# A decoder layer on eight cores: merged score calls, first weights in two halves on two queues, spread buffers cleared by GpSimd, new orders

### Which function is being tuned?

```python
# x, ctx: (32, 128, 256) float32
qkv = x @ w_qkv.T                        # 16 heads of 16
q, k = rms_norm(q), rms_norm(k)
attn = softmax(einsum('bhnd,bhmd->bhnm', q, k) * scale)
y = attn @ v
Vn = v / maximum(norm(v), NORM_EPS)
y = y - sum(y * Vn, -1) * Vn
x = layernorm(x + y @ w_proj.T)

q, k, v = x @ Wq.T + bq, ctx @ Wk.T + bk, ctx @ Wv.T + bv
# softmax within blocks of 8 tokens, 16 heads
x = layernorm(x + blockwise_attention(q, k, v, block=8))

gate, up = x @ (w_gate / 127).T, x @ (w_up / 127).T     # int32 weights, hidden 768
x = layernorm(x + (silu(gate) * up) @ (w_down / 127).T)
```

### What was edited?

- The two halves of a tile's scores become one call of eight pairs of products with one semaphore step; both exponentials of a tile wait for all of its scores.
- The query, key and value weights are split by rows (one chunk of 128 input features each) rather than by columns: chunk 0 on ScalarE's queue, chunk 1 on SyncE's queue, right after the first tile of x. The first tile takes both products of chunk 0 and then both of chunk 1.
- `k_spread` is cleared by GpSimd in four pieces instead of by VectorE in one, `v_spread` in two pieces; GpSimd's list is reordered around them.
- The warm-up tile is 128 wide and read four times over; there are 7 warm-up products instead of 8.
- The lists of ScalarE, VectorE and TensorE are reordered: among others `keys(0)` comes before `turn_qk(0)`, ScalarE copies and squares tile 0's values before it squares its queries and keys, tiles 0 and 1 and then 2 and 3 go through the block attention as pairs, and the products of `down` for tile 3 come last and in one stretch.

```diff
@@ -32,7 +32,7 @@
 SCORE_SCALE = DH ** -0.5
 FAR = 1e30
 WARM_COLS = 512
-WARM_UPS = 8
+WARM_UPS = 7
 
 V_BANK = (0, 1, 2, 3)
 QK_BANK = (4, 5, 4, 5)
@@ -96,7 +96,7 @@
         parity = place("parity", [P, 2], F32)
         minus_half = place("minus_half", [P, 1], F32)
         rms_eps = place("rms_eps", [P, 1], F32)
-        warm = place("warm", [P, WARM_COLS], F16)
+        warm = place("warm", [P, P], F16)
 
         x_in = place("x_in", [P, NT, C, P], F32)
         ctx_in = place("ctx_in", [P, NT, C, P], F32)
@@ -221,8 +221,8 @@
             def load_ctx(t):
                 sp.dma_start(ctx_in[:, t, :, :].rearrange("p c t -> p (c t)"), ctx_feat[t, :, :]).then_inc(sem("ctx_in"), 16)
 
-            def load_values_weights():
-                sp.dma_start(wqkv[:, :, 2 * D:3 * D], w_qkv[:, :, 2 * D:3 * D]).then_inc(sem("wv"), 16)
+            def load_qkv_weights(c):
+                sp.dma_start(wqkv[:, c, :], w_qkv[:, c, :]).then_inc(sem(f"wqkv{c}"), 16)
 
             def load_biases():
                 sp.dma_start(bias_qk[:, 0:C], b_q.rearrange("o (c p) -> p (o c)", p=P),
...
@@ -261,8 +261,8 @@
                 sp.dma_start(out[t, :, :], x2_tok[:, t, :]).then_inc(sem("out_stored"), 16)
 
             load_x(0)
+            load_qkv_weights(1)
             load_x(1)
-            load_values_weights()
             load_x(2)
             load_x(3)
             load(wxkv, w_kv, "wxkv")
@@ -284,9 +284,8 @@
 
         @block.scalar
         def _(act):
-            def load_queries_keys_weights():
-                for c in range(C):
-                    act.dma_start(wqkv[:, c, 0:2 * D], w_qkv[:, c, 0:2 * D]).then_inc(sem(f"wqk{c}"), 16)
+            def load_qkv_weights(c):
+                act.dma_start(wqkv[:, c, :], w_qkv[:, c, :]).then_inc(sem(f"wqkv{c}"), 16)
 
             def logs_and_exps():
                 act.preload_act_table_set("natural_log_exp_and_others")
...
                                scale=parity[:, 0:1]).then_inc(sem("q_even"), 1)
 
             def exps(t, c):
-                act.wait_ge(sem("scores_done"), C * t + c + 1)
+                act.wait_ge(sem("scores_done"), t + 1)
                 if t >= 2:
                     act.wait_ge(sem("pv_done"), C * (t - 2) + c + 1)
...
@@ -408,76 +407,76 @@
                 act.activation(hid_hi[:, k, :, :, :].rearrange("p j t k -> p (j t k)"), hid[:, k % 2, :], ACT.Copy)\
                     .then_inc(sem("hid_hi"), 1)
 
-            load_queries_keys_weights()
+            load_qkv_weights(0)
             logs_and_exps()
-            square(0)
             copy_values(0)
             square_values(0)
+            square(0)
             log_mean(0)
+            square(1)
             exp_root(0)
-            square(1)
+            square_values(1)
+            log_mean(1)
+            exp_root(1)
             copy_values(1)
-            square_values(1)
-            copy_values(2)
-            log_mean(1)
-            copy_even(0)
-            exp_root(1)
-            copy_keys(0)
             square_values(2)
             key_feat(0)
+            copy_keys(0)
+            copy_even(0)
...
@@ -523,37 +522,46 @@
                 pool.wait_ge(sem("consts"), 7)
                 pool.tensor_copy(mask_k[:, :, :], block_k[:, :].unsqueeze(1).to_broadcast([P, H, STRIP])).then_inc(sem("mask"), 1)
 
-            def clear_values():
-                pool.memset(v_spread[:, :, :, :, :].rearrange("p t g a d -> p (t g a d)"), 0.0).then_inc(sem("v_zero"), 1)
+            def clear_keys(n):
+                part = k_spread[:, n // 2, H // C // 2 * (n % 2):H // C // 2 * (n % 2 + 1), :]
+                pool.memset(part.rearrange("p h t -> p (h t)"), 0.0).then_inc(sem("k_zero"), 1)
+
+            def clear_values(n):
+                pool.memset(v_spread[:, 2 * n:2 * n + 2, :, :, :].rearrange("p t g a d -> p (t g a d)"), 0.0).then_inc(sem("v_zero"), 1)
 
             constants()
-            clear_values()
+            clear_values(0)
+            clear_values(1)
             value_unit(pool, 0)
+            clear_keys(0)
+            clear_keys(1)
+            clear_keys(2)
+            weights_float(pool, 0)
+            clear_keys(3)
+            weights_float(pool, 1)
+            along(pool, 0)
             value_unit(pool, 1)
-            value_unit(pool, 2)
-            weights_float(pool, 0)
-            value_unit(pool, 3)
-            weights_float(pool, 1)
-            weights_float(pool, 2)
-            along(pool, 0)
             share(pool, 0)
             along(pool, 1)
+            deviation(1, 0)
             share(pool, 1)
-            deviation(1, 0)
+            value_unit(pool, 2)
+            value_unit(pool, 3)
             along(pool, 2)
             deviation(1, 1)
             share(pool, 2)
             along(pool, 3)
             share(pool, 3)
             deviation(1, 2)
+            weights_float(pool, 2)
             deviation(1, 3)
...
-            def clear_keys():
-                dve.memset(k_spread[:, :, :, :].rearrange("p c h t -> p (c h t)"), 0.0).then_inc(sem("k_zero"), 1)
-
...
@@ -756,117 +761,116 @@
                 scale_by(3, t, x2_tok, "out_ready")
 
             warm_tile()
-            clear_keys()
             parities()
             sum_squares(0)
             sum_values(0)
+            sum_squares(1)
             newton(0)
+            normalise(0)
+            newton(1)
+            normalise(1)
             invert_values(0)
-            normalise(0)
-            sum_squares(1)
             sum_values(1)
+            copy_odd(0)
             invert_values(1)
-            newton(1)
-            copy_odd(0)
-            normalise(1)
+            value_rows(0)
+            copy_odd(1)
             sum_values(2)
             invert_values(2)
-            key_feat(1)
-            copy_odd(1)
-            sum_values(3)
-            invert_values(3)
-            value_rows(0)
             sum_squares(2)
             newton(2)
             normalise(2)
-            sum_squares(3)
-            value_rows(1)
-            newton(3)
-            normalise(3)
+            key_feat(1)
             along_unit(0)
             dots(0)
...
             statistics2(0)
             spread2(0)
+            statistics2(1)
+            spread2(1)
+            norm2(0)
             block_max(2)
-            norm2(0)
             below_max(2)
-            block_sums(1)
-            block_mean(1)
+            block_max(3)
+            below_max(3)
+            norm2(1)
             x2_low(0)
-            block_max(3)
-            statistics2(1)
-            below_max(3)
-            spread2(1)
+            x2_low(1)
             block_sums(2)
             block_mean(2)
-            norm2(1)
+            block_sums(3)
+            block_mean(3)
             statistics2(2)
             spread2(2)
...
             norm3(0)
             residual3(2)
+            statistics3(2)
+            spread3(2)
             residual3(3)
-            statistics3(2)
             statistics3(3)
-            spread3(2)
             spread3(3)
             norm3(1)
...
@@ -874,6 +878,23 @@
 
         @block.tensor
         def _(pe):
+            def qkv_half(t, c):
+                first, last = c == 0, c == C - 1
+                pe.wait_ge(sem(f"wqkv{c}"), 16)
+                i = pe.matmul(ps[:, QK_BANK[t], :], x_in[:, t, c, :], wqkv[:, c, 0:2 * D], start=first, stop=last)
+                if last:
+                    i.then_inc(sem("qk_done"), 1)
+                i = pe.matmul(ps[:, V_BANK[t], 0:D], x_in[:, t, c, :], wqkv[:, c, 2 * D:3 * D], start=first, stop=last)
+                if last:
+                    i.then_inc(sem("v_done"), 1)
+
+            def qkv_first(t):
+                pe.wait_ge(sem(f"x_in{t}"), 16)
+                qkv_half(t, 0)
+
+            def qkv_second(t):
+                qkv_half(t, 1)
+
             def qk(t):
                 pe.wait_ge(sem(f"x_in{t}"), 16)
                 if t >= 2:
@@ -881,14 +902,10 @@
                     pe.wait_ge(sem("q_even"), t - 1)
                     pe.wait_ge(sem("q_odd"), t - 1)
                 for c in range(C):
-                    if t == 0:
-                        pe.wait_ge(sem(f"wqk{c}"), 16)
                     i = pe.matmul(ps[:, QK_BANK[t], :], x_in[:, t, c, :], wqkv[:, c, 0:2 * D], start=c == 0, stop=c == C - 1)
                 i.then_inc(sem("qk_done"), 1)
 
             def v(t):
-                if t == 0:
-                    pe.wait_ge(sem("wv"), 16)
                 pe.wait_ge(sem(f"x_in{t}"), 16)
                 for c in range(C):
                     i = pe.matmul(ps[:, V_BANK[t], 0:D], x_in[:, t, c, :], wqkv[:, c, 2 * D:3 * D], start=c == 0, stop=c == C - 1)
@@ -902,20 +919,20 @@
                     i = pe.transpose(ps[:, QK_BANK[t], j * P:(j + 1) * P], qk_n[:, t % 2, j * P:(j + 1) * P], identf[:, :])
                 i.then_inc(sem("qk_turned"), 1)
 
-            def scores(t, c):
-                if t == 0 and c == 0:
+            def scores(t):
```

(251 more changed lines are left out.)

13 lines of the change are left out of this document (5 added, 8 removed).

### Where does the old version spend its time?

How to read it: one execution, slowest core, us unless ns; L and a number is a source line. 1 busy time by engine, 2 the same in 40 slices (tenths; PEclk the granted TensorE clock), 3 DMA queues, 4 the chain that set the end, 5 groups by cost and what they waited for, 6 DMA issues and landing times.

```text
span 86.4 us, 1941 instructions; the slowest of 8 cores (86.2 to 86.4 us)
## 1 busy us (share of the span) xinstructions
PE 74.5 (86%) x728; PEld 52.3 (60%) x728; DVE 57.6 (67%) x142; ACT 40.9 (47%) x83; POOL 36.4 (42%) x58
## 2 busy tenths in 40 slices
PE   2997979999999997999988999994889999999300
PEld 1333545485338664557947857652589999999200
DVE  2599989975156596553888696979666633368860
ACT  2302386362589388576425617265632954750000
POOL 5998013020964223530552223231462196569040
PEclk9999999999999999999999999999999999999985
DMA  1889989999993012313100000000000000000122
GB/s 13 254 185 320 290 98 242 260 287 313 320 284 115 0 40 44 72 21 62 33 8 0 0 0 0 11 0 0 0 8 0 0 0 0 0 0 0 61 92 90
DMA packets 7112, 7.62 MB, mean 88 GB/s; under 512 B 3392, under 2 KB 5824, under 8 KB 7104
## 3 DMA queue, kind: packets, MB, share of 16 engines
q1 hardware_dynamic: 6816, 6.98, 30.3%
q10 hardware_dynamic: 288, 0.52, 1.9%
HBM read 5.90 MB, written 0.52 MB: 74 GB/s over the span
## 4 chain that ended last, share of the span: by engine, by line
PE 69%; DVE 14%; ACT 6%; issue 5%; POOL 1%; POOLq 1%; ACTq 0%; DVEq 0%
PE ps L1051 13%; DVE k_spread L577 8%; PE ps L1067 7%; PE ps L917 6%; PE ps L993 5%; PE ps L886 4%; PE ps L935 4%; PE ps L971 4%; PE ps L1008 4%; PE ps L964 4%; PE ps L956 4%; PE ps L902 2%; ACT e L342 2%; PE ps L1025 2%; PE ps L1015 2%
## 5 line engine op out<-in xcount | busy, mean ns | idle before, releaser
L496 POOL TENSOR_TENSOR rstd<-ve,minus_half 128x1 f32<-128x1 f32 x12 | 6.6, 550 | 12.1 <-DVE ve L663 12.1
L342 ACT ACTIVATE e<-ps 128x1024 f32<-128x1024 f32 x8 | 8.2, 1025 | 5.2 <-PE ps L917 5.0
L202 POOL TENSOR_TENSOR hid_lo<-hid,hid_hi 128x512 fp32r<-128x512 f32 x6 | 7.7, 1296 | 5.2 <-ACT hid_hi L408 5.2
L886 PE MATMUL ps<-wqkv,x_in 128*128 128x512 f32 x16 | 8.1, 620 | 0.1
L577 DVE MEMSET k_spread<- 128x8192 f32 x1 | 6.9, 6885 | 1.6 <-issue 1.6
L741 DVE SCALAR_TENSOR_TENSOR hid<-ps,silu 128x512 f32<-128x512 f32 x6 | 4.1, 690 | 5.7 <-ACT silu L403 4.6
L667 DVE TENSOR_SCALAR x_tok<-x_tok,mv,rstd 128x256 f32<-128x256 f32 x12 | 5.3, 439 | 2.3 <-POOL rstd L496 2.0
L1051 PE MATMUL ps<-x_hi,wgate 128*128 128x256 f32 x24 | 6.1, 289 | 0.5 <-issue 0.5
L657 DVE BATCH_NORM_STATS2 st<-x_tok 128x6 f32<-128x256 f32 x12 | 5.0, 424 | 2.2 <-POOL x_tok L196 2.1
L182 POOL TENSOR_TENSOR y_along<-v_one,y_dot 128x256 f32<-128x256 f32 x4 | 2.5, 620 | 9.2 <-DVE y_dot L647 9.2
L917 PE MATMUL ps<-q_m,k_t 32*128 32x256 f32 x64 | 5.7, 426 | 0.7 <-ACT k_t L327 0.3
(11 more groups left out here) (108 smaller groups left out, 191.5 us busy)
## 6 DMA issues: line engine op xcount, KB each, us to landing
igate<-in_w_gate SPq DMA_DIRECT2D x1, 768.0 KB, 8.3
iup<-in_w_up SPq DMA_DIRECT2D x1, 768.0 KB, 10.2
idown<-in_w_down SPq DMA_DIRECT2D x1, 768.0 KB, 12.8
v_spread<-v_rows SPq DMA_DIRECT2D x16, 34.0 KB, 2.0
wqkv<-in_w_qkv ACTq DMA_DIRECT2D x2, 256.0 KB, 4.4
x_in<-in_x_feat SPq DMA_DIRECT2D x4, 128.0 KB, 4.9
wxkv<-in_w_kv SPq DMA_DIRECT2D x1, 512.0 KB, 6.6
ctx_in<-in_ctx_feat SPq DMA_DIRECT2D x4, 128.0 KB, 6.1
```

The source lines that it names most:

```text
L202: eng.tensor_tensor(hid_lo[:, k, :, :, :].rearrange("p j t k -> p (j t k)"), hid[:, k % 2, :], f32(hid_hi[:, k, :, :, :].rearrange("p j t ...
L342: act.activation(e[:, t % 2, c, :, :], ps[:, 0:ROWS, c * D:(c + 1) * D], ACT.Exp, scale=SCORE_SCALE / 4)\
L496: pool.tensor_tensor(rstd[n - 1][:, t:t + 1], ve[n - 1][:, t:t + 1], minus_half[:, :], ALU.pow).then_inc(sem(f"rstd{n}"), 1)
L886: i = pe.matmul(ps[:, QK_BANK[t], :], x_in[:, t, c, :], wqkv[:, c, 0:2 * D], start=c == 0, stop=c == C - 1)
```

### How long did it take before?

| what | us |
|---|---|
| time, median of 3 runs | 90.3 (89.61 to 90.3) |
| the profiled execution | 89.53 |
| its span (slowest core; all cores 86.2 to 86.4) | 86.4 |
| TensorE busy | 74.5 (86%) |
| VectorE busy | 57.6 (67%) |
| ScalarE busy | 40.9 (47%) |
| GpSimd busy | 36.4 (42%) |
| warm-up products (L1073, 8 of them) | 3.6 |
| score products (L917, 64 of them) | 5.7 |

### Did it help?

Slower: a run takes 2.9% more time than it did.

The changed kernel takes 92.1 us (median, 91.84 to 92.69 in 4 runs) against 89.95 us before (89.46 to 90.3 in 4): a ratio of 1.029, with a 95% interval of 1.024 to 1.034. It is slower by 2.9%. The slowest core's span went from 86.4 to 89.7 us. The cores, which lay within 0.2 us of each other, now lie between 86.0 and 89.7 us.

The account below looks back on a forecast made before the run. TensorE was taken to bound the kernel, busy 74.5 of 86.4 us. Gains of 0.5 (start), 0.2 (middle), 0.5 (pairs) and 0.4 (tail) sum to 1.6 us off 90.3, so 88.7 us, range 87.0 to 90.7.

Parts of the forecast that it names:

- GpSimd clears 8192 elements in about 7.0 us: free.: Clearing on GpSimd: about 7.0 us, keys' copy starts near 25 us instead of 18.19, needed past 43, so no cost.
- The strongest way to the other side.: First tiles: GpSimd falls late, its products hold VectorE then TensorE; 1.5 us new idle, 91.8 us; slower by over 1%: 0.13.
- The start gains 0.5 us.: First tiles: most of the freed 6.88 us lands where nothing waited; keys(0) ahead of the turn waiting for qk_n gains 0.5 us.
- The middle gains 0.2 us: From 30 to 50 us: about 1.3 us idle; merged scores keep other TensorE work ahead of each next tile, 0.2 us gained.
- the pairs 0.5 us: From 55 to 65 us: TensorE idles 1.9 us; handling tiles 2 and 3 as a pair saves half a microsecond.
- which the change neither removes nor shortens: From 13 to 81 us: almost every piece of the chain is TensorE's own work; only its idle time and the tail shrink.
- The tail gains 0.4 us.: After the last product at 80.74 us: statistics of two tiles (0.66) follow; tile 2 done earlier saves about 0.4 us.

Follow-up runs that it names:

- the kernel with two forms changed: Changed kernel, clears left on GpSimd, v_top as a tensor_reduce and q_m's odd half as a tensor_tensor with a broadcast column: 87.35 us, ratio 0.969.

### Why was the prediction wrong?

**The main cause.** The forecast was 88.7 us, faster by 1.6; the kernel took 92.1 us, slower by 2.9%. What it missed is that GpSimd's memsets hold up a VectorE operation for as long as they last. `v_top`, a tensor_scalar of 16 float32 elements from SBUF to SBUF, was issued at 16.26 us and lasted 5.65 us, until three back-to-back clears of `k_spread` (5.29 us) had ended. `q_m` stood behind it in VectorE's order, the first scores wait for `q_m`, and TensorE idled 3.74 us. With that one operation written as a tensor_reduce (without its floor of 1e-24 under the sums), and the clears left where they are, the kernel took 86.66 us, a ratio of 0.967 to the kernel before, so the hold and what follows from it cost some 5.4 us (92.1 less 86.66). With VectorE doing the clear again it took 87.58 us. The kernel before, with nothing but the clears moved to GpSimd, took 92.79 us. These three runs show the cause from both sides.

**The clock added to it.** After the hole the granted clock of core 3, one of the two slowest, was 0.50 from 22 to 28 us, the lower level. The chain has 2.09 us for the first scores, 3.71 us for the products of `qk(2)` and 2.15 us for `keys(1)`, 7.95 us together. At the full clock the kernel before has 1.29, 1.91 and 1.72 us for as many products, 4.92 us. So about 3.0 us more went there on that core. Cores 0 and 7 of the changed kernel make a closer pair: both have the hole, both start their first scores at nearly the same moment, and from 22 to 28 us core 0 shows a granted clock of 0.72 and core 7 one of 1.00. First core 0, then core 7, the scores of tiles 0 and 1 (start, duration, and in brackets the wait before them):

```profile
20.82 1.15 PE L934 MATMUL ps<-q_m,k_t 32*128 32x256 f32 x16 [2.91 <-DVE q_m L631]
28.24 1.15 PE L934 MATMUL ps<-q_m,k_t 32*128 32x256 f32 x16
```

```profile
20.86 1.15 PE L934 MATMUL ps<-q_m,k_t 32*128 32x256 f32 x16 [3.25 <-DVE q_m L631]
26.58 1.15 PE L934 MATMUL ps<-q_m,k_t 32*128 32x256 f32 x16
```

Core 0 starts the second scores 1.7 us later, and its span is 1.3 us longer (87.3 against 86.0 us). That the low clock follows from the hole agrees with the kernel of the changed `v_top`, where neither is seen: there the granted clock from 20 to 30 us is 1.00 on all eight cores. With filler products in the hole it was 1.00 on six of eight cores, against one of eight without them, but the time of that kernel spread from 89.47 to 93.58 us; so this share is known from pairs of cores and not as a time of the whole program.

**"GpSimd clears 8192 elements in about 7.0 us: free."** This is the step that failed. The duration was right (four clears, 7.1 us). The keys' copy started later than the 25 us that was said (at 32.10 us on core 3), and no product waited for it. But the price was looked for only in who waits for the cleared buffer, and not in what else runs beside the clears. In the kernel before, GpSimd's memset of 3.73 us ran beside VectorE's own memset of 6.88 us, which gave no warning. But there was a small sign elsewhere: on core 4 one `v_top` took 0.97 us instead of 0.17 us and ended with a cast of GpSimd (18.93 to 20.39 us).

```profile
19.45 0.97 DVE L612 TENSOR_SCALAR v_top<-v_sums 128x16 f32<-128x16 f32 x1
```

The Trainium skill has the rule, in SBUF — State Buffer, "Who interferes with whom": GpSimd shares one pair of SBUF ports with VectorE, a VectorE operation in a 2-port mode needs that pair, and the one that comes second is blocked for the whole instruction. The traces agree for `v_top`, which ended within 0.03 us of the clears both in the changed kernel and in the kernel before with GpSimd's clears. They show more than one instruction of waiting, too: it lasted through three memsets in a row, to the end of the third. The Trainium skill, VectorE: DVE Perf Modes, "Why PSUM operands drop a tier", says that an operand in PSUM rules the 2-port mode out; `q_m`, which reads PSUM, took 0.48 us wholly beside the clears (at 23.24 us, in the kernel with `v_top` in another form), and agrees.

**"The strongest way to the other side."** It was said that GpSimd falls late with its own products and holds VectorE and TensorE up by data, for 91.8 us. The engines and the place were right, the mechanism was not: no product of GpSimd was waited for there. That its 91.8 us lies close to the measured 92.1 us is luck. With GpSimd's list untouched and `v_top` in another form the loss vanished.

**"The start gains 0.5 us."** On some cores it gained, on the slowest it lost. The sum of squares, put near 10 us again, started at 9.39 to 12.21 us over the cores, against 10.13 or 10.14 us on all eight before. The end of tile 0's products, put near 8.8 us, lay between 8.17 and 10.98 us, against 8.91 to 9.72 us before. The slowest cores waited up to 2.3 us for a chunk of 384 KB that is now the first thing that TensorE needs, and on some of them the first pair of products took 2.05 us instead of 1.10 us. With the old loads and order put back, tile 0 ended at 8.62 to 9.73 us. What it came to is read in the kernel with only `v_top` mended: the first scores start at 17.64 us on the earliest core and at 20.51 us on the latest with `keys(1)`, 1.72 us of products, still to come; in the kernel before they start at 20.20 us with `keys(1)` done. That is some 0.8 us early on the one and 2.0 us late on the other. The spread comes with the new start, its loads and first products, and not with the missing clear: with VectorE clearing again and the new start kept, the first scores still start at 17.63 to 19.96 us; with the old start put back as well, at 18.00 to 18.67 us.

**"The middle gains 0.2 us, and the pairs 0.5 us."** Neither came as idle time saved. In the kernel with only `v_top` mended, TensorE is busy 36.76 us from 30 to 70 us, against 36.73 us before; its longest wait there, 1.3 us, is now for the norm of a tile (`x_tok`). The gain lay where nothing was counted, in TensorE's own work, "which the change neither removes nor shortens": the 64 score products, merged into one call per tile, keep it busy for 4.6 us instead of 5.7 us.

**"The tail gains 0.4 us."** Right in direction, undersized. TensorE ended 5.7 us before the last instruction (80.7 of 86.4 us) in the kernel before, and 4.8 us before it (80.28 of 85.1) in the one with `v_top` mended, a gain of about 0.8 us.

So the rest of the change does leave a faster kernel, by 3.3% with `v_top` in another form. On its slowest core 1.1 us of it is in the scores and about 0.8 us in the tail; the other parts were not separated. It was outweighed by an interaction that no term of the sum had.

### What carries over to other kernels?

Before work goes to GpSimd because it is idle, list the VectorE operations that will run beside it, and look for float32 tensor_scalar operations from SBUF to SBUF: however short, one of them can last as long as a whole row of GpSimd instructions. A short operation with a huge duration in the timeline, that ends when an instruction of the other engine ends, is the sign of it; a tensor_reduce or a source in PSUM avoided it here. The tensor_reduce left out the floor that `v_top` is there for; a form that keeps it was not tried. An idle stretch at the start of a busy engine can be the better place for a clear: with VectorE clearing again in its first 10 us, the changed kernel took 87.58 us instead of 92.1 us. And look at all cores for the sign, since the kernel before showed it for `v_top` on core 4 and not on the slowest core.

### What did the runs show of the hardware that was not expected?

- Cutting the clear into pieces did not let VectorE in: `v_top` waited through three back-to-back memsets of 1.8 us each, not through one. On core 3 of the changed kernel it was issued at 16.26 us, beside GpSimd's product of two SBUF tensors that ended at 16.65 us.
- What GpSimd does decides who is held up. `root_sq`, a VectorE tensor_tensor with both inputs in SBUF, took 0.19 us inside a GpSimd memset (25.18 to 26.98 us, in the kernel with two forms changed) and 1.13 us beside a GpSimd cast, which reads SBUF (25.43 to 26.90 us, in the kernel with the clears on VectorE). The Trainium skill, SBUF — State Buffer, "Who interferes with whom", has this rule too: two SBUF inputs collide with a GpSimd instruction that reads SBUF and not with one that only writes it. The two rows agree.
- The same collision sits further on in the changed kernel, at 54.35 us: the norm of a tile, beside the cast of `wdown`, takes 1.53 us, where 0.41 us is the median of the twelve, and TensorE waits 1.31 us for it. Core 3, the timeline:

```profile
54.27 1.46 POOL L214 CAST wdown<-idown 128x1536 fp32r<-128x1536 int32 x1
54.35 1.53 DVE L672 TENSOR_SCALAR x_tok<-x_tok,mv,rstd 128x256 f32<-128x256 f32 x1
55.93 0.44 PE L1001 MATMUL ps<-identf,x_tok 128*128 128x128 f32 x2 [1.31 <-DVE x_tok L672]
```

It was not tried to move the cast. The changed kernel with VectorE clearing again and the two with `v_top` in another form have the same wait of 1.3 us, so part of the gain that the new orders could have in the middle seems to be held back by it.
